# Copies of the negative row maxima issued from two queues instead of one

## The diff under test

The sync engine waits for the first part of the negative maxima and issues the copy of that part alone. ScalarE waits for the second part and issues the copy of it, once before the first phase of an attention, and then after the exponentials of the last step of each phase but the last. Both copies still count on one semaphore, and the bytes moved are the same.

```diff
                 for ph in range(PHASES):
                     g, c = divmod(ph, NC)
-                    sp.wait_ge(*nm_rest(b, PHASES * a + ph + 1))
-                    for part in range(2):
-                        sp.dma_start(QS[96 + part:97 + part, c, GH * g:GH * g + GH, :].bitcast(F32),
-                                     nm[:, part, :].bitcast(F32)).then_inc(nm_in.sem, 16)
+                    sp.wait_ge(*nm_head(b, PHASES * a + ph + 1))
+                    sp.dma_start(QS[96:97, c, GH * g:GH * g + GH, :].bitcast(F32),
+                                 nm[:, 0, :].bitcast(F32)).then_inc(nm_in.sem, 16)
...
+                def copy_rest(ph):
+
+                    g, c = divmod(ph, NC)
+                    act.wait_ge(*nm_rest(b, PHASES * a + ph + 1))
+                    act.dma_start(QS[97:98, c, GH * g:GH * g + GH, :].bitcast(F32),
+                                  nm[:, 1, :].bitcast(F32)).then_inc(nm_in.sem, 16)
+
+                copy_rest(0)
                 for ph in range(PHASES):
                     for kt in range(KT):
...
                         if kt == 0 and ph >= 1:
                             reciprocals(PHASES * a + ph - 1)
+                        if kt == TURN_AT and ph < PHASES - 1:
+                            copy_rest(ph + 1)
                 reciprocals(PHASES * a + PHASES - 1)
```

## What the kernel has to compute

```python
def _L3_conv_ref(x, w_qkv, b_qkv, w_out, b_out, gamma1, beta1, gamma2, beta2):
    HEADS = 8
    ...
    xn = _layernorm(xp, gamma1, beta1)
    qkv = xn @ w_qkv + b_qkv
    q, k, v = jnp.split(qkv, 3, axis=-1)
    ...
    scores = jnp.einsum('bhqd,bhkd->bhqk', q, k) * scale
    attn = jax.nn.softmax(scores, axis=-1)
    o = jnp.einsum('bhqk,bhkd->bhqd', attn, v)
    ...
x = x + _L0_conv_ref(_gn(x), ...)
x = x + _L1_conv_ref(_gn(x), ...)
x = x + _L2_conv_ref(_gn(x), ...)
x = x + _L3_conv_ref(_gn(x), ...)
```

## Baseline

| what | value |
|---|---|
| time, median of 3 | 5132.19 us (5129.77 to 5133.94) |
| time of the profiled execution | 5128.04 us |
| its span | 5126.2 us |
| granted TensorE clock, mean | 0.868 |
| PE busy in the span | 4178.4 us (82%) |
| PE busy in 4984 to 5080 us (an attention's four turns) | 90.66 of 96 us |
| ACT busy in the span | 2119.7 us (41%) |
| DMA QS<-nm | 128 issues of 8.0 KB, median 1.9 us from issue to landing |
| idle before L1400 (key scores) until DMA QS<-nm, over the span | PE 42.4 us in 38 cases, PEld 72.8 us in 64 cases |

### Its profile

One profiled execution on the slowest core, in us unless ns is written; L12 is line 12 of the kernel. 1 busy time (PEld: TensorE's weight loads), 2 busy tenths in 40 slices (PEclk: granted clock), 3 DMA queues, 4 the chain that ended last, 5 costly groups with the idle time before them and its releaser, 6 DMA issues.

```text
span 5126.2 us, 46896 instructions
## 1 busy us (share of the span) xinstructions
PE 4178.4 (82%) x17450; PEld 1981.5 (39%) x17450; DVE 3659.2 (71%) x4992; ACT 2119.7 (41%) x2567; POOL 2008.9 (39%) x681
## 2 busy tenths in 40 slices
PE   5699966999669996699966989679896798967988
PEld 2254422444224442344323444234442344423443
DVE  6865778657786578775787757877668775787766
ACT  4234542335424354243542435424354243542435
POOL 3531535415354053440534505445054450544505
PEclk7699977999779997799977999779997799977999
DMA  1020100211002100021000210002200022000120
GB/s 38 0 59 14 37 9 1 59 25 26 9 0 59 31 21 9 3 57 38 14 8 9 51 43 9 9 9 50 50 1 9 9 50 50 1 9 9 42 50 9
DMA packets 62966, 125.91 MB, mean 25 GB/s; under 512 B 18825, under 2 KB 21001, under 8 KB 62482
## 3 DMA queue, kind: packets, MB, share of 16 engines
q1 hardware_dynamic: 62738, 122.91, 10.4%
HBM read 12.23 MB, written 8.39 MB: 4 GB/s over the span
## 4 chain that ended last, share of the span: by engine, by line
PE 49%; DVE 23%; issue 10%; SPq 6%; ACT 6%; POOL 3%; DMA 2%; DVEq 0%; ACTq 0%; POOLq 0%
PE PS L1400 9%; PE PS L1348 9%; PE PS L1295 8%; PE PS L1127 6%; SPq L305 3%; DVE work L850 3%; DVE work L852 3%; DVE mx L959 3%; PE PS L1186 3%; PE PS L1102 3%; PE PS L1224 3%; PE PS L1439 2%; SPq L295 2%; DMA QS<-nm 2%; POOL work L398 1%
## 5 line engine op out<-in xcount | busy, mean ns | idle before, releaser
L959 DVE TENSOR_REDUCE mx<-PS 128x1 f32<-128x512 f32 x2048 | 1278.8, 683 | 414.8 <-PE PS L1295 414.2
L628 ACT ACTIVATE PT<-PS 128x1024 f32<-128x1024 f32 x1024 | 1000.5, 1022 | 855.8 <-PE PS L1400 833.1
L414 POOL TENSOR_TENSOR piece<-PT 128x2048 f32<-128x2048 f32 x48 | 220.2, 4588 | 1885.5 <-ACT PT L628 1885.5
L1295 PE MATMUL PS<-KS,QS 96*128 96x512 f32 x2048 | 840.5, 469 | 65.0 <-DVE mx L959 29.4
L414 POOL TENSOR_TENSOR piece<-piece,PT 128x2048 f32<-128x2048 f32 x192 | 879.8, 4582 | 15.4 <-ACT PT L628 0.5
L394 POOL TENSOR_TENSOR work<-work,Crep 128x1024 f32<-128x1024 f32 x256 | 615.9, 2407 | 389.5 <-DVE work L850 191.6
L1400 PE MATMUL PS<-QS,KS 98*128 98x512 f32 x2048 | 673.0, 420 | 42.7 <-DMA QS<-nm 42.4
L1295 PEld LDWEIGHTS PS<-KS,QS 96*128 96x128 f32 x2048 | 374.5, 197 | 561.7 <-DVE mx L959 402.4
L1224 PE MATMUL PS<-dstk,sel 128*128 128x512 f32 (+1 forms) x640 | 317.3, 571 | 319.2 <-DVE work L852 127.9
L1348 PE MATMUL PS<-PT,Vt 128*32 128x512 f32 x4096 | 547.1, 606 | 25.3 <-DVE oT L983 18.8
L548 ACT ACTIVATE PS<-PS,Aneg 128x1024 f32<-128x1024 f32 x256 | 278.3, 1087 | 626.2 <-PE PS L1224 595.5
(11 more groups left out here) (205 smaller groups left out, 5135.4 us busy)
## 6 DMA issues: line engine op xcount, KB each, us to landing
QS<-piece SPq DMA_DIRECT2D x384, 128.0 KB, 2.4
KS<-piece SPq DMA_DIRECT2D x384, 128.0 KB, 2.4
xin<-x SPq DMA_DIRECT2D x8, 1024.0 KB
out<-xr SPq DMA_DIRECT2D x8, 1024.0 KB, 4.0
W<-wpack SPq DMA_DIRECT2D x2, 1024.0 KB
QS<-nm SPq DMA_DIRECT2D x128, 8.0 KB, 1.9
W<-wpack SPq DMA_DIRECT2D x1, 576.0 KB
W<-wpack SPq DMA_DIRECT2D x2, 256.0 KB
```

The costliest lines, as they stand in the source:

```text
L414: pool.tensor_tensor(total, first, PT[:, i % PT_RING, :, :], ALU.add).then_inc(sum_pool.sem, 1)
L628: act.activation(PT[:, i % PT_RING, 2 * pr:2 * pr + 2, :], PS[:, 2 + 2 * pr:4 + 2 * pr, :], ACT.Exp, scale=SCALE).then_inc(p_sb.sem, 1)
L959: dve.tensor_reduce(mx[:, at, cc:cc + 1], PS[:, row_slot(n, cc), :], AX.X, ALU.max).then_inc(r_max.sem, 1)
L1295: pe.matmul(PS[:, row_slot(n, cc), :], QS[0:kd, c, h, q * P:q * P + P], KS[0:kd, h, cc * N:cc * N + N], start=True, stop=True).then_inc(r_ ...
```

## Timing with the edit

Change in run time: -0.44%.

| | before | after |
|---|---|---|
| time, median of 5 | 5129.77 us (5126.29 to 5133.94) | 5106.53 us (5104.48 to 5109.85) |
| ratio, with 95% interval | | 0.9956 (0.9941 to 0.9970) |
| span of the profiled execution | 5126.2 us | 5104.2 us |
| PE idle before the key scores until QS<-nm | 42.4 us in 38 cases | 28.1 us in 22 cases |
| PEld idle there | 72.8 us in 64 cases | 52.8 us in 39 cases |

What follows compares the result with a forecast made beforehand. TensorE was taken to set the pace (90.7 of 96 us busy), its key scores waiting once per phase for two copies; 1.33 us per attention over 16 attentions gave 21 us, so 5111 us, range 5103 to 5123.

Steps and rivals of the forecast that it cites:

- Last phase: 0.4 to 0.45 us back: Turn to the last phase: no row scores fill TensorE's 0.40 us idle gap, so 0.4 to 0.45 us comes back.
- ScalarE waits for nothing it needs: ScalarE's wait for the second part is free: exponentials end 5072.16, part 5072.38, and its next work needs the waiting scores.
- First phase: about 0.6 us back: Turn to the first phase: second copy no longer follows the first behind K copies; TensorE idle 1.60 us, about 0.6 returns.
- Middle phases: 0.15 us back in each: Turns to the two middle phases: only the weight load waits, 0.17 us, and 0.15 us comes back in each.
- The sum: Per attention 0.6 + 2 x 0.15 + 0.43 = 1.33 us; 16 attentions give 21 us, 0.4%.
- That a copy from ScalarE's queue lands much later: Rival: landing after 3.5 us instead of 1.9 loses about 0.9 us in each of 64 turns, about 5175 us; no separate chance.
- That the two engines' issues take turns in one place: Rival: issues alternate in one shared place, halving the gain in later turns, about 5118 us; no separate chance.

## Review

### Why the prediction was right, and where its sum was not

The prediction was 5111 us with a range of 5103 to 5123; the kernel took 5106.53 us, 0.44% less than before.

**Main cause.** About half of the 22.6 us are shorter waits of TensorE for the copies, 11.5 us by the median turn and 14.3 us by idle time. The other half came with less time at the lower granted clock of 1.2 GHz: 21.1 us less in the trace, worth up to 10.5 us.

The later of the two copies of the negative maxima, for which TensorE's key scores wait, landed 3.03 us after the first part was begun and now lands after 2.43 us (medians of the turns inside an attention). TensorE's idle time until these copies fell from 42.4 to 28.1 us in the whole execution. With two queues at the turn to the last phase alone the kernel took 5110.02 us, 0.9962 of the time before, of which the shorter waits are 7.4 us; with two queues only at the turns to the middle phases it took 5123.22 us, 0.9990. At the last turn both halves of the change count: two queues without the earlier first part gave 0.29 us, the earlier first part on one queue 0.31 us, both together 0.46 us, and then TensorE has no idle time left there.

**Last phase: 0.4 to 0.45 us back.** Right. It was 0.46 us in the median.

**ScalarE waits for nothing it needs.** Right. At the last turn its exponentials ended at 5050.67 us and the second part was written from 5050.63 to 5050.91; its issue at 5050.94 took 0.51 us, and its next exponentials came at 5053.76, when their scores were there.

**First phase: about 0.6 us back.** This term was too large: it measured 0.26 us. The step took the spacing of the two issues for the gain and left the landing of the copy that is now last as it was. As it says, the first part's copy still goes out behind the K copies at the same time, 2.14 us after the first part was begun (medians of the 16 first turns, here and below). But in the kernel before that copy landed at 4.15 us and the other, issued at 2.78, at 4.65; so even with the landing unchanged only 0.50 us could come back. And now it lands at 4.39 us, 0.24 us later. So does the last K copy ahead of it, 2.66 us after its issue instead of 2.42. Of the eight kernels the four with a copy from ScalarE at this turn all show these later landings, and the four others do not. How ScalarE's copy delays those of the other queue is not shown; that they share the DMA engines is the likely reason. With two queues at this turn alone TensorE was still idle for 1.32 us instead of 1.61.

**Middle phases: 0.15 us back in each.** This failed: it was 0.00 us in the median. The step read the weight load's wait of 0.17 us as lost time. TensorE's matmuls were not waiting: the row scores ran until the key scores could start, 3.17 us after the first part before and 3.18 us after. The kernel with two queues at these turns alone has no shift there. It was 5 us faster all the same, as much as this step gives for 32 turns; but that is a coincidence by its trace, which has 9.4 us less at half clock and no turn shortened in the median.

**The sum.** It was to be 1.33 us for each attention, 21 us. Measured in the steps it is 0.72 us, 11.5 us; counted as idle time it is 42.4 - 28.1 = 14.3 us. With the waits alone the kernel would have taken about 5115 to 5118 us, which is still inside the range. That the total came so near to 5111 us was luck: what the first and middle phases did not give was made up by the granted clock, for which the prediction had no term. The trace has 21.1 us less at 1.2 GHz, worth up to 10.5 us. Between the two attentions of the samples alone it has 23.8 us less (13.7 instead of 37.5), and 2.7 us more elsewhere.

**What stays open.** Why the time at 1.2 GHz fell is not shown. That it fell is no accident of one trace: the granted clock averages 0.8694 over five executions of the changed kernel and 0.8672 over 21 of the kernel before, which is an estimated 28 us less at half clock (25 us against 0.8675, the average of 15 later executions of the kernel before). But with no wait shortened in the median, at the middle turns alone, the kernel was still some 5 us faster, at 0.8681, so part of the clock's share has nothing to do with the waits. The rest looks tied to the last turn of the first attention: four kernels with that turn shortened had 13.7 to 23.9 us at half clock before the second attention, two with it as before had 37.5 and 41.0, as before the change 37.5. But the kernel that had all turns shortened except that one showed 23.9 us and took 5113.97 us, and each of these counts is one trace. And with the first turns alone shortened the clock averaged 0.8691 against 0.8675 beside it, though that kernel's stages between the attentions had 37.5 us as before. So no rule comes out of these runs.

**The rivals.** That a copy from ScalarE's queue lands much later, after 3.5 us, did not occur: it was 1.8 us in the median against 1.8 from the sync engine's. The price set on this rival was also added up wrongly: 0.9 us in each of 64 turns is 58 us, so 5190 us and not 5175. That the two engines' issues take turns in one place is refuted by the run that let both wait for the second part: both issued at 5054.37 and ran 0.50 and 0.51 us side by side. The Trainium skill, page "DMA: Bandwidth & Descriptors", section "Issuing engines are not separate DMA queues", says that transfers of all issuers share the same 16 engines, and that issuing from several saves only the issuing time. The traces agree: the two issues, 1.14 us in a row before, ran side by side, but when the issues started at the same moment ScalarE's copy took 2.1 us to land instead of 1.8.

### What to carry to other kernels

When a consumer waits for several small copies, count from the landing of the last one: issue each on a queue of its own, as soon as its own data is there, if the second issuer is idle then. Credit the gain only where the matmuls themselves, not the weight loads, are idle, and take a copy's time to land from one with the same traffic around it, since a copy from a second queue can delay those in flight (here they landed 0.24 us later). Here a change of a few tenths of a microsecond in each pass came with less time at the lower granted clock, partly in stages far from it, worth as much again as the waits; and executions of one kernel (one queue, earlier first part) differed by 21 us at mean clocks of 0.867 and 0.870. So compare the clock of both kernels, over all executions, before the whole difference is put down to the wait.

### What was not expected of the hardware

The granted clock of a stretch can be in one of two patterns with the same work and the same idle time before it. After a wait of 1.65 us for VectorE, 20 small matmuls took 4.05 us, most of it at 1.2 GHz, in one trace and 2.48 us at 2.4 GHz in the other, and a stage with two such stretches of 3.4 us was 3.1 us longer than without (108.3 against 105.2 us from the last turn of the first attention to the first row maximum of the second, in sample 4 before and with two queues at the middle turns alone). The page "TensorE: Matmul & The Clock Gate" of the Trainium skill, section "Part 1: The HAM clock gate (the "warmup" mystery)", says that the number of matmuls at the low clock at a kernel's start varies between runs of one kernel. No two traces here are of one kernel, so this number is not shown; but the mean clock of the kernel before did vary, from 0.866 to 0.869 over 36 executions, and its time from 5121.90 to 5135.48 us.

Of two 8 KB copies issued at the same moment from two queues, the sync engine's landed after 1.8 us and ScalarE's after 2.1; issued 0.3 us apart, both landed after 1.8. And an 8 KB copy issued by ScalarE amid a train of 128 KB copies from the sync engine went with a landing 0.24 us later for the last copies of that train.
